# One maximum over two heads' banks, scores in three single banks, scattered rows spread over the steps

### What is the reference?

```python
scores = jnp.einsum('bhqd,bhkd->bhqk', Q, K)          # 16 heads of 16, causal
scores = jnp.where(causal, -jnp.inf, scores)
attn = jax.nn.softmax(scores / jnp.sqrt(jnp.float32(HEAD_DIM)), axis=-1)
ctx = jnp.einsum('bhqk,bhkd->bhqd', attn, V)
...
buf = buf.at[idx, safe_pos].add(x * keep[:, None])    # rows go to their expert's slots
```

### What was edited?

- The three banks for U, R and T become two places of two banks. A unit fills one place, and one reduce of VectorE takes the maxima of both banks. R and T take the first bank of a place.
- The four banks for S become a ring of three, one head each. S is scheduled for a single head, and the exponential is taken head by head.
- The scheduler counts a switch of TensorE's array shape (full, row tiles, column tiles) as 0.1 us, models the causal cut, and has new durations.
- GpSimd scatters four tiles of rows first; the other 28 follow one by one, each in a step of the first round that needs no causal cut. The waits of the first outputs are split accordingly.

```diff
-    BANKS = 3
+    PLACES = 2
+    SRING = 3
+    LOAD_STEPS = (4 * TERMS + 2) // 2
...
+        SWITCH, POLL = 0.1, 0.1
+        pe, dve, act, pool, mode = 0.0, 0.0, 0.0, 0.0, None
+        free_at, freed_by, turn = [0.0] * self.PLACES, [None] * self.PLACES, 0
+        scored_at = [0.0] * self.SRING
+        made, valued = {}, {}
...
+        SHAPE = dict(R="full", T="full", S="full", U="row tiles", V="column tiles")
+        def ready(kind):
+            return pe + (SWITCH if mode != SHAPE[kind] else 0.0)
...
             if u_next < len(self.units) and len(negated) < 2:
-                options.append((max([pe] + [bank_at[b] for b in banks(2)]), 2, "U", u_next))
-            if s_next < 2 * n_steps:
-                n, pair = s_next // 2, s_next % 2
+                j, u = self.units[u_next]
+                loaded = (j // QT - 1) * self.PER + self.LOAD_STEPS - 1 if u == 0 and j % QT == 0 and j > 0 else None
+                if loaded is None or loaded in valued:
+                    options.append((max(ready("U"), free_at[x], valued[loaded] + 5.0 if loaded is not None else 0.0), 2, "U", u_next))
+            if s_next < HPG * n_steps:
+                n, h = s_next // HPG, s_next % HPG
                 j = self.item_of[n]
-                if j in row_at and n < v_next + 4 and not (n >= 4 and n - 4 not in valued):
-                    options.append((max(pe, scored_at[pair], row_at[j]), 3, "S", (n, pair)))
-            if v_next < n_steps and 2 * v_next + 1 < s_next:
+                if j in row_at and n < v_next + 4:
+                    options.append((max(ready("S"), scored_at[s_next % self.SRING], row_at[j]), 3, "S", (n, h)))
+            if v_next < n_steps and HPG * v_next + HPG - 1 < s_next:
                 at = made[v_next]
                 if self.steps[v_next][2] == 0:
                     at = max(at, sum_at)
-                options.append((max(pe, at), 4, "V", v_next))
+                options.append((max(ready("V"), at), 4, "V", v_next))
             at, _, kind, what = min(options)
+            mode = SHAPE[kind]
+            if kind in "RTU":
+                by, turn = freed_by[x], turn + 1
             if kind == "R":
-                j, b = what, banks(1)[0]
-                events.append(("R", j, b, bank_by[b]))
...
+                pe = at + 0.3
+                act = max(act, pe + POLL) + 0.62
+                free_at[x] = act
...
             elif kind == "U":
                 j, u = self.units[u_next]
                 _, ch, w, pairs = self.unit(j, u)
-                two = banks(2)
-                events.append(("U", j, u, [(b, bank_by[b]) for b in two]))
+                events.append(("U", j, u, x, by))
+                freed_by[x] = ("U", j, u)
                 diag = ch == self.place(j)[1]
-                pe = at + len(pairs) * (0.03 + 0.00042 * w + (0.14 if diag else 0.0))
-                for side, b in enumerate(two):
-                    bank_by[b] = ("U", j, u, side)
-                    dve = max(dve, pe + 0.1) + 0.13 + 0.00104 * len(pairs) * w
-                    bank_at[b] = dve
-                turn += 2
+                pe = at + len(pairs) * (0.01 + 0.00042 * w + (0.07 if diag else 0.0))
+                dve = max(dve, pe + POLL) + 0.15 + 0.00105 * 2 * len(pairs) * w
+                free_at[x] = dve
...
             elif kind == "S":
-                n, pair = what
-                events.append(("S", n, pair))
-                pe = at + 0.03 + 0.00086 * width(n) + (0.12 if width(n) < BLK or self.steps[n][2] == 4 * self.steps[n][1] else 0.0)
-                act = max(act, pe + 0.1) + 0.19 + 0.00167 * width(n)
-                scored_at[pair] = act
+                n, h = what
+                events.append(("S", n, h))
+                pe = at + 0.005 + 0.00042 * width(n)
+                act = max(act, pe + POLL) + 0.19 + 0.000815 * width(n)
+                scored_at[s_next % self.SRING] = act
                 made[n] = act
+                if h == HPG - 1 and self.steps[n][2] >= 4 * self.steps[n][1]:
+                    pool = max(pool, act + POLL) + 0.64
+                    made[n] = pool + POLL
                 s_next += 1
             else:
                 events.append(("V", n))
-                pe = at + 0.1 + 0.0019 * width(n)
+                pe = at + 0.04 + 0.00168 * width(n)
                 valued[n] = pe
...
-        pS = c.enter_context(nc.psum_tensor("at_pS", [P, 2, 2, BLK], F32))
-        pM = c.enter_context(nc.psum_tensor("at_pM", [P, BANKS, BLK], F32))
+        pS = c.enter_context(nc.psum_tensor("at_pS", [P, SRING, BLK], F32))
+        pM = c.enter_context(nc.psum_tensor("at_pM", [P, Body.PLACES, 2, BLK], F32))
...
+        UNDER = -(-ctxt.shape[2] * ctxt.shape[3] // ROW)
+        sent = [sem(f"at_sent{x}") for x in range(3)]
...
-                for t in range(TILES):
+                def send(t):
+                    group = min(t // UNDER, len(sent) - 1)
                     pool.indirect_dma_start(moe_in, bass.IndirectOffsetOnAxis(ap=scatter_at[:, t:t + 1], axis=0),
-                                            rows[:, t, :], None).then_inc(sent, 16)
+                                            rows[:, t, :], None).then_inc(sent[group], 16)
+                unsent = list(range(UNDER, TILES))
+                for t in range(UNDER):
+                    send(t)
...
-                        if e[0] == "S" and e[2] == 1:
+                        if e[0] == "S" and e[2] == HPG - 1:
                             _, qt, kt = b.steps[e[1]]
                             r = kt - 4 * qt
                             if r >= 0:
-                                pool.wait_ge(p_ok, (rnd * STEPS + e[1]) * 2 + 4)
+                                pool.wait_ge(p_ok, (rnd * STEPS + e[1] + 1) * HPG)
                                 pool.nop().then_inc(cut_relay, 1)
                                 block = prob[:, e[1] % RING, :, r * P:(r + 1) * P]
                                 nc.gpsimd.affine_select(block, block, [[0, HPG], [1, P]], ALU.is_ge, zero,
                                                         base=0, channel_multiplier=-1).then_inc(cut, 1)
+                            elif b.first and unsent:
+                                send(unsent.pop(0))
...
-                def maxima(rnd, b, j, u, places):
+                def maxima(rnd, b, j, u, place, by):
                     s, qt = b.place(j)
                     qs, ch, width, pairs = b.unit(j, u)
                     i = 4 * qt + qs
-                    for _, by in places:
-                        until_free(rnd, b, by)
+                    until_free(rnd, b, by)
                     for x, r in enumerate(pairs):
-                        to = [pM[:, bank, x * width:(x + 1) * width] for bank, _ in places]
+                        to = [pM[:, place, odd, x * width:(x + 1) * width] for odd in range(2)]
...
-                def scores(rnd, b, step, pair):
+                def scores(rnd, b, step, h):
                     s, qt, kt = b.steps[step]
-                    n = rnd * STEPS + step
-                    if kt == 0 and pair == 0:
+                    if kt == 0 and h == 0:
                         j = b.item_of[step]
                         pe.wait_ge(row_in[j % 2], row_landed(rnd, j))
-                    r = max(0, kt - 4 * qt)
-                    pe.wait_ge(p_ok, n * 2 + pair + 1)
-                    for odd in range(2):
-                        last = nc.tensor.matmul(pS[:, pair, odd, r * P:], k[s][0:ROWS_OF[odd], odd, pair, kt * P:(kt + 1) * P],
-                                                q[s][0:ROWS_OF[odd], odd, pair, qt * BLK + r * P:(qt + 1) * BLK], start=True, stop=True)
-                    last.then_inc(s_made, 1)
+                    r, odd, pair = max(0, kt - 4 * qt), h % 2, h // 2
+                    x = step * HPG + h
+                    if x >= SRING:
+                        pe.wait_ge(p_ok, rnd * STEPS * HPG + x - SRING + 1)
+                    elif not b.first:
+                        pe.wait_ge(p_ok, rnd * STEPS * HPG)
+                    nc.tensor.matmul(pS[:, x % SRING, r * P:], k[s][0:ROWS_OF[odd], odd, pair, kt * P:(kt + 1) * P],
+                                     q[s][0:ROWS_OF[odd], odd, pair, qt * BLK + r * P:(qt + 1) * BLK],
+                                     start=True, stop=True).then_inc(s_made, 1)
...
-                def exps(rnd, b, step, pair):
+                def exps(rnd, b, step, h):
                     _, qt, kt = b.steps[step]
                     n = rnd * STEPS + step
                     r = max(0, kt - 4 * qt)
-                    act.wait_ge(s_made, n * 2 + pair + 1)
-                    if pair == 0:
+                    act.wait_ge(s_made, n * HPG + h + 1)
+                    if h == 0:
                         act.wait_ge(pv, n + 1)
-                    nc.scalar.activation(prob[:, step % RING, pair * 2:pair * 2 + 2, r * P:], pS[:, pair, :, r * P:],
```

(79 more changed lines are left out.)

29 lines of the change are left out of this document (13 added, 16 removed).

### What did one profiled run look like?

The page is one execution under the profiler, slowest core; times in us unless marked ns, Lnnn a source line. Parts: engine busy times, 40 slices in busy tenths (PEclk is TensorE's granted clock), DMA queues, the critical chain, the costliest instruction groups (busy, mean ns, idle before and its releaser), DMA issues. The chain is left out here.

```text
span 2095.3 us, 32464 instructions
## 1 busy us (share of the span) xinstructions
PE 1796.3 (86%) x10219; PEld 916.0 (44%) x10306; DVE 1422.4 (68%) x3931; ACT 952.2 (45%) x1278; POOL 570.9 (27%) x454
## 2 busy tenths in 40 slices
PE   4999998788875784488999999899999998899997
PEld 4444555466564452122322222222222226678776
DVE  7458886589895887488888888788888842211121
ACT  4014332534340564255766776577656673121211
POOL 4000000388887565400101010101010012222221
PEclk7899999899997896688999999999999999999999
DMA  4200000000000367220303030403021006232320
GB/s 151 102 0 1 0 0 0 1 1 0 1 0 0 128 181 185 79 47 1 72 1 72 2 73 1 62 13 72 2 54 19 1 1 252 70 124 80 128 74 12
DMA packets 66749, 108.15 MB, mean 52 GB/s; under 512 B 15480, under 2 KB 50430, under 8 KB 64048
## 3 DMA queue, kind: packets, MB, share of 16 engines
q1 hardware_dynamic: 61232, 95.12, 16.7%
q0 software_dynamic: 5376, 11.27, 1.6%
HBM read 69.49 MB, written 40.18 MB: 52 GB/s over the span
## 5 line engine op out<-in xcount | busy, mean ns | idle before, releaser
L1862 DVE TENSOR_REDUCE at_peak<-at_pM 128x1 f32<-128x512 f32 (+3 forms) x1152 | 705.4, 657 | 144.8 <-PE at_pM L1723 82.3
L1821 ACT ACTIVATE at_prob<-at_pS 128x1024 f32<-128x1024 f32 (+3 forms) x640 | 541.5, 895 | 291.2 <-PE at_pS L1756 168.5
L1771 PE MATMUL at_pO<-at_prob,op_v 128*17 128x512 f32 (+3 forms) x2560 | 298.7, 539 | 29.9 <-POOL at_prob L1682 28.7
L1756 PE MATMUL at_pS<-op_q,op_k 97*128 97x512 bf16 (+7 forms) x1193 | 309.7, 362 | 9.2 <-ACT at_prob L1821 2.5
L1723 PE MATMUL at_pM<-op_k,op_q 64*128 64x512 bf16 (+3 forms) x1280 | 235.3, 373 | 69.3 <-DVE at_peak L1862 52.2
L1682 POOL TENSOR_SCALAR_AFFINE_SELECT at_prob<-at_prob 128x512 f32<-128x512 f32 x128 | 81.5, 637 | 773.0 <-ACT at_prob L1821 772.7
L1723 PEld LDWEIGHTS at_pM<-op_k,op_q 64*128 64x128 bf16 x1280 | 65.0, 94 | 390.2 <-DVE at_peak L1862 340.3
L1756 PEld LDWEIGHTS at_pS<-op_q,op_k 97*128 97x128 bf16 (+1 forms) x1280 | 95.0, 99 | 141.6 <-ACT at_prob L1821 59.5
L2070 PE MATMUL me_pH<-me_xT,ex_w 128*128 128x320 f32 x512 | 141.1, 437 | 0.6 <-DVE me_xT L2119 0.6
L2080 PE MATMUL me_pO<-ex_w,me_h 128*128 128x256 f32 x640 | 139.7, 379 | 0.6 <-ACT me_h L2101 0.6
L2080 PEld LDWEIGHTS me_pO<-ex_w,me_h 128*128 128x128 f32 x640 | 120.9, 190 | 17.4 <-ACT me_h L2101 1.1
(11 more groups left out here) (242 smaller groups left out, 2542.8 us busy)
## 6 DMA issues: line engine op xcount, KB each, us to landing
ex_w<-in_w SPq DMA_DIRECT2D x16, 1024.0 KB, 8.2
split_rows<-pj_parts SPq DMA_DIRECT2D x32, 384.0 KB, 3.9
op_q<-split_rows SPq DMA_DIRECT2D x96, 128.0 KB, 3.7
op_k<-split_rows SPq DMA_DIRECT2D x96, 128.0 KB, 3.9
moe_in<-ss_empty SPq DMA_DIRECT2D x20, 258.0 KB, 4.4
ex_xe<-moe_in SPq DMA_DIRECT2D x8, 645.0 KB, 4.3
v_padded<-pj_vp SPq DMA_DIRECT2D x32, 136.0 KB, 3.2
op_v<-v_padded SPq DMA_DIRECT2D x8, 544.0 KB, 3.6
```

Of the source, the lines that this page charges most:

```text
L1756: last = nc.tensor.matmul(pS[:, pair, odd, r * P:], k[s][0:ROWS_OF[odd], odd, pair, kt * P:(kt + 1) * P], q[s][0:ROWS_OF[odd], odd, pair, ...
L1771: last = nc.tensor.matmul(pO[32 * h:32 * h + VCOLS, r * P:], v[s][:, kt, h * VCOLS:(h + 1) * VCOLS], prob[:, step % RING, h, r * P:], star ...
L1821: nc.scalar.activation(prob[:, step % RING, pair * 2:pair * 2 + 2, r * P:], pS[:, pair, :, r * P:], ACT.Exp, scale=HD ** -0.5).then_inc(p_ ...
L1862: nc.vector.tensor_reduce(peak[:, pairs[0]:pairs[-1] + 1, odd, qs, ch], pM[:, bank, 0:len(pairs) * width].rearrange("p (r k) -> p r k", r= ...
```

### What were the times without the change?

| | before |
|---|---|
| median time, us (3 runs) | 2096.83 (2096.05 to 2097.67) |
| profiled execution, us | 2097.07 |
| its span, us | 2095.3 |
| TensorE busy in the span | 86% |
| VectorE busy in the span | 68% |
| ScalarE busy in the span | 45% |
| GpSimd busy in the span | 27% |
| maximum reduces (L1862), count and busy us | 1152, 705.4 |
| exponentials (L1821), count and busy us | 640, 541.5 |
| scatters to the experts (L1669), count and busy us | 32, 31.3 |
| causal cuts (L1682), count and busy us | 128, 81.5 |

### What happened to the run time?

The edit saved 1.8% of the run time.

The changed kernel takes 2058.91 us (median of four runs, 2056.83 to 2061.2) against 2097.02 us (2096.05 to 2097.67): a ratio of 0.9819, with a 95% interval of 0.9804 to 0.9835, or 38.1 us less.

The account below looks back on a forecast made before the run. The prediction took TensorE and VectorE to bind together in the long middle. From 2096.8 us, minus 19 (start), minus 18 (middle), plus 3 (tail) gave 2063 us, with 2035 to 2090 us in 8 of 10 cases.

Parts of the forecast that it names:

- The scatters at the start: Attention's start: the first value product's 19.18 us wait behind 32 GpSimd scatters goes with four scatters first, minus 19 us.
- The claim that the late scatters delay no cut: After the attention's start: the other scatters stand between causal cuts and should delay none of them.
- The middle of the attention: Long middle, TensorE and VectorE binding together: 0.05 to 0.06 us less a step, over some 320 steps about minus 18 us.
- The relief that the forecast expected from whole places: Long middle: TensorE fills one place while the other is reduced, so some of its 48 us without work can be had.
- The forecast's strongest way to a slower kernel: Single score banks: five shape changes a step, not four, adding 32 us, so 2110 us; slower by over 0.2%: chance 0.07.
- The saving of one merged reduce: VectorE's maxima: one reduce over both banks saves one fixed part, an estimated 0.05 to 0.1 us a unit.
- The exponentials and the tail: ScalarE: four exponentials of 512 take about 2.18 us against 1.94 us for two of 1024; plus 3 us at the tail.

### Why was the prediction right, and where it was wrong?

The forecast was 2063 us, with 2035 to 2090 us as its range and a faster kernel as by far the likeliest; measured were 2058.91 us. The measured 38.1 us have two causes of about equal size. GpSimd's scatters no longer hold up the first value product, which alone gave 20.2 us. And in the first round TensorE waits less for VectorE's maxima, above all in items 2 to 4, which took 12.2 us less. The forecast had the first cause and its size. It put the second half of the gain in the middle of the attention, where almost none was found, and that the sum still came within 4 us is luck: it gave some 18 us to all steps alike, and 18.3 us came (2077.16 to 2058.91 us), but mostly at the start. By the stages of the profiled executions the changed kernel gained over the old one with spread scatters 3.4 us in item 1, 12.2 us in items 2 to 4, 3.1 us in items 5 to 8, and 2.6 us in all three later rounds.

**The scatters at the start: right, and half of the gain.** The claim was that GpSimd's 32 scatters, worked off before its first causal cut, hold up the first value product, and that moving 28 of them away gives the 19 us of that wait. Moving them alone brought the old kernel from 2097.36 to 2077.16 us, 20.2 us, and putting them back alone made the changed kernel 21.3 us slower. That is about half of the 38.1 us. The wait itself was 19.2 us in the old kernel, and without it item 1 ended 19.9 us sooner, counted from the attention's first matmul. It was 21.3 us in the changed kernel with the scatters put back, and item 1 ended 23.5 us later for it. The claim that the late scatters delay no cut held to within 2 us: items 2 to 8 took 1.6 us longer in the old kernel, and the same time in the changed one.

**The middle of the attention: the wrong step.** The forecast took 0.05 to 0.06 us off each of some 320 steps, about 18 us, on the ground that TensorE and VectorE bind there together and a cheaper reduce with whole places relieves both. The two middle rounds took 212.2 and 214.75 us before and 212.3 and 214.2 us after; all three later rounds together gave 1.9 us. TensorE is the one that binds there. With half of every maximum left out of the changed kernel, VectorE had 66 us less to do in a middle round of 212 us, and the round was only 3.0 us shorter; ScalarE is busy for 153 us of it. TensorE is busy for 204.6 us. That it is TensorE's own work and its changes of shape that fill the rest is argued from these three numbers; no run took work from TensorE itself. The forecast took VectorE to bind there too, with four reduces of 512, 2.66 us, in a step of 2.62 us. Over a whole middle round of 80 steps VectorE is busy for 182.7 / 80 = 2.28 us a step, and a step takes 2.65 us.

The relief that the forecast expected from whole places did come, but other losses took it back. These are TensorE's waits for the maxima and for the exponentials in the first middle round, before and after (line, tile and what it waited for: us, times, longest):

```profile
PE at_pM L1723 <- DVE at_peak L1862: 7.2, 12, 1.4
PE at_pS L1756 <- ACT at_prob L1821: 0.4, 1, 0.4
```

```profile
PE at_pS L1778 <- ACT at_prob L1842: 2.4, 9, 0.4
PE at_pM L1743 <- DVE at_peak L1882: 1.5, 6, 0.4
```

The waits for VectorE fell by 5.7 us, and those for ScalarE to free a bank of scores rose by 2.0 us. In the last round the first fell from 6.5 to 1.0 us and the second rose from 1.8 to 7.4 us.

A second loss is likely in TensorE's changes of array shape: the order built for a middle round has 343 of them rather than 314, as single heads of scores stand between the other kinds of work. The timeline of the changed kernel, its weight loads left out, gives the price of one, and the pace of its reduces and exponentials:

```profile
1307.43 5.77 DVE L1882 TENSOR_REDUCE at_peak<-at_pM 128x2 f32<-128x1024 f32 x5 [0.46 <-PE at_pM L1743]
...
1309.25 0.39 PE L1743 MATMUL at_pM<-op_k,op_q 64*128 64x512 bf16 x2
...
1309.57 0.83 PE L1778 MATMUL at_pS<-op_q,op_k 128*128 128x512 bf16 x3
1310.00 2.56 ACT L1842 ACTIVATE at_prob<-at_pS 128x512 f32<-128x512 f32 x5 [0.49 <-PE at_pS L1778]
1310.33 0.39 PE L1743 MATMUL at_pM<-op_k,op_q 64*128 64x512 bf16 x2
1310.65 0.39 PE L1778 MATMUL at_pS<-op_q,op_k 97*128 97x512 bf16 x1
1310.99 0.39 PE L1743 MATMUL at_pM<-op_k,op_q 64*128 64x512 bf16 x2
```

A single score matmul lasts 0.39 us from start to end in the records and three in a row 0.83 us, so matmuls of one shape start (0.83 - 0.39) / 2 = 0.22 us apart. A score matmul after a unit of maxima starts 0.32 us after it (1309.25 to 1309.57), and so 0.10 us is the switch. By that the 29 more would be about 3 us a round, an estimate. The Trainium skill, "TensorEngine Tiling (Array Packing)", section Key Properties, says that changing the tiling mode drains TensorE; the 0.10 us here agree with that. But an order that was built without counting the switches has 25 more still in each middle round, and these rounds took 211.9 and 214.4 us, no longer than in the changed kernel. So the price of a switch does not simply add up there, and how the gains and losses of a middle round balance stays open. The merged reduce is worth 2.3 us of it: with two reduces in its place a middle round took that much longer. The forecast's strongest way to a slower kernel was that single banks of scores add one switch a step, 32 us in all. The order has only 109 more over the four rounds, some 11 us by the same estimate.

**Where the other half came from: items 2 to 4 of the first round.** A round makes the first maxima of the next round in advance, as a lead. The first round has to make those and all of its own, 180 units rather than 144, and it starts without a lead. Before, VectorE was behind at the head of each item, and TensorE stood 0.8 us or more before every unit until the next item's row of maxima was out. This is TensorE's timeline between items 2 and 3 of the old kernel with its scatters spread, from the last units before the row (L1752) to the first scores (L1765):

```profile
883.14 0.39 PE L1732 MATMUL at_pM<-op_k,op_q 64*128 64x512 bf16 x2 [0.86 <-DVE at_peak L1871]
...
884.45 0.39 PE L1732 MATMUL at_pM<-op_k,op_q 64*128 64x512 bf16 x2 [0.85 <-DVE at_peak L1871]
885.22 0.61 PE L1752 MATMUL at_pM<-identb,at_neg 128*128 128x128 bf16 x4 [0.38 <-DVE at_neg L1880]
886.63 0.61 PE L1732 MATMUL at_pM<-op_k,op_q 64*128 64x512 bf16 x2 [0.81 <-DVE at_peak L1871]
888.09 0.61 PE L1732 MATMUL at_pM<-op_k,op_q 64*128 64x512 bf16 x2 [0.85 <-DVE at_peak L1871]
889.55 0.61 PE L1732 MATMUL at_pM<-op_k,op_q 64*128 64x512 bf16 x2 [0.84 <-DVE at_peak L1871]
891.00 0.61 PE L1732 MATMUL at_pM<-op_k,op_q 64*128 64x512 bf16 x2 [0.85 <-DVE at_peak L1871]
891.55 0.61 PE L1765 MATMUL at_pS<-op_q,op_k 97*128 97x512 bf16 x1
```

Units follow each other by 1.46 us at the end. The same place in the changed kernel:

```profile
882.59 0.61 PE L1743 MATMUL at_pM<-op_k,op_q 64*128 64x512 bf16 x2 [0.52 <-DVE at_peak L1882]
883.72 0.61 PE L1743 MATMUL at_pM<-op_k,op_q 64*128 64x512 bf16 x2 [0.53 <-DVE at_peak L1882]
884.35 1.46 PE L1778 MATMUL at_pS<-op_q,op_k 97*128 97x512 bf16 x3
```

Here they follow by 1.13 us, and the row was made ahead of these units. From the copy of item 2's sum to item 3's first score matmul 879.76 to 891.55 = 11.8 us went by before and 877.62 to 884.35 = 6.7 us now. Over items 2 to 4 TensorE's waits for VectorE's maxima add up to 21.0 us before and 8.0 us now, and the items took 12.2 us less (133.8 to 121.6 us). That VectorE's maxima held TensorE up there is shown by halving them: in the old kernel with spread scatters these items then took 125.3 us, 8.5 us less, and in the changed kernel 121.5 us, no less. Over the whole kernel the two are 18.3 us apart with full maxima and 2.8 us with halved ones (the old one longer by 3.8 us in items 2 to 4 and shorter by 3.0 us in the last round).

The merged reduce gives 4.1 us of the 12.2 us: with two reduces in its place the items took 125.7 us. The other 8.1 us come from the new order, the places and the ring of three banks together; which of them carries how much was not separated. The count of the switches has a part in it, since without it these items took 126.6 us. Over the whole kernel, the steps from the old one to the new are 20.2 us for the scatters, 6.6 us for the order, the places and the ring of three (2077.16 to 2070.54), and 11.6 us for the merged reduce (2070.54 to 2058.91). The first two are uncertain by some 3 us, as the runs with spread scatters lie between 2075.16 and 2081.0 us; by the attention in the profiled executions the three steps are 17.5, 9.6 and 11.9 us.

**The saving of one merged reduce: too small.** The forecast gave it 0.05 to 0.1 us a unit. Over the kernel the reduces are busy for 636.9 us rather than 705.4 us, and 68.5 us over 576 units are 0.12 us a unit. It is more where they follow each other without a gap: eight of 512 took 5.32 us in the old kernel, 1.33 us for two, and five merged ones 5.77 us, 1.15 us each. The Trainium skill, "Advanced Engine Details and Errata", section The Read-Write Bubble, says that VectorE shows the memory's latency between instructions, and lists large tiles and, on this chip, one instruction that reads several PSUM banks as ways around it. The 0.12 us a unit agree with that.

**The exponentials and the tail: right in sign, somewhat too large.** Four single exponentials were put at 2.18 us a step against 1.94 us for two double ones, with 3 us more at the end, where no maxima are left. In the changed kernel five in a row took 2.56 us, so four take 2.05 us. ScalarE is busy for 10 us more in a middle round, 153 of 212 us. The last two items of the kernel, which have no maxima beside them in either kernel, took 24.2 us rather than 22.2 us, so the tail costs about 2 us. In the whole last round this is hidden, as its other items gained more and the round is 1.4 us shorter. It shows with halved maxima in both kernels: the changed one's last round was 3.0 us longer than the old one's.

### What carries over to other kernels?

Look at the first pass of a pipelined loop by itself: here 36.8 of the 38.7 us by which the attention's last copy came earlier lay in 279 us of start-up, and the loop's steady rounds did not move. A queue of cheap issues (0.97 us each, 1.28 us from one to the next) ahead of the first instruction that others wait for is a wait of their sum; put only those ahead that something needs, and the rest where that engine is idle. When an engine that is not the binding one gets less work, expect the gain only in stretches where the trace shows the binding engine waiting for it, and count these waits instead of the busy shares. To see what they are worth, cut that engine's work in half in both kernels: if the kernels then take nearly the same time, the change had only relieved those waits.

### What did the runs show of the hardware?

A long idle wait at the start can cost TensorE speed after it. In the changed kernel with its scatters put back, the last unit of maxima before the wait of 21.3 us ran at the 2.4 GHz level (0.39 us a pair), and the value product after it took 1.91 us; without the wait the product took 1.05 us. The granted clock from 829 us to item 1's copy was 0.57 with the wait and 0.67 without. From that product to the copy 8.0 us went by with the wait and 5.9 us without, so the lower level cost about 2 us. In the old kernel the same product took 1.91 us with the wait of 19.2 us and also without it, when only the scatters were spread: there the unit before it ran at the 1.2 GHz level either way (0.61 us a pair), and the wait had no higher level to take. In items 2 to 4 the clock was 0.86 before, 0.85 with the scatters spread, and 0.90 with the whole change: TensorE idled less there, and its clock was higher with it, but some of these items' units still ran at the 1.2 GHz level (0.61 us a pair instead of 0.39 us at 2.4 GHz). The Trainium skill, "TensorE: Matmul & The Clock Gate", Part 1 (The HAM clock gate), says that the throttled state is the default and activity releases it; the granted clocks of 0.57 with the wait and 0.67 without it agree.

A middle round of one and the same order also varies by about 2 us with the clock granted: with all scatters first, the first middle round took 210.3 us at a clock of 1.00, and 212.3 us at 0.98 in the changed kernel. The 2.3 us a middle round that the merged reduce is worth were measured at equal clocks of 0.98, in both middle rounds, but they are no larger than this.
